# Constant products into unused PSUM banks in TensorE's idle stretches of a four-layer kernel

### Which function is being tuned?

```python
x = L0_attn_x                                                  # (1, 2048, 128)
x = x + _layernorm(_L0_attn_ref(_layernorm(x), ...))           # state-space layer, 32 heads, 16 chunks of 128 rows
x = x + _layernorm(_L0_ffn_ref(_layernorm(x), ...))            # gated MLP, 128 -> 512 -> 512 -> 512 -> 128
x = x + _layernorm(_L1_attn_ref(_layernorm(x), ...))           # causal attention, one head
x = x + _layernorm(_L1_ffn_ref(_layernorm(x), ...))            # 8 experts, each row goes to the argmax of x @ centroids.T
```

### Which lines change?

A helper `fill(bank, n)` issues n products on TensorE: the identity as the weights, 256 columns of constants as the moving operand, float32, into a PSUM bank that holds nothing at that moment. Nothing reads the results. 41 products in all are put at eleven places; in the last two steps of the state-space layer the order of the calls is written out, with a wait on the copy out of the bank that is filled, and in the routing a wait on the copy out of the bank `pi`.

```diff
+    def fill(self, bank, n):
+        for _ in range(n):
+            self.nc.tensor.matmul(bank[:, 0:2 * P], self.ident, self.const[:, 1:3, :].rearrange("p j d -> p (j d)"), start=True, stop=True)
...
             scores(0)
+            p.fill(p_y, 8)
             t.wait_ge(S("w_out_in"), 16)
...
-            for c in (NT - 2, NT - 1):
-                y_turn(c, c % 2)
-                y_multiply(c)
+            y_turn(NT - 2, 0)
+            y_multiply(NT - 2)
+            p.after(t, "b_turned_out", NT - 1)
+            p.fill(pt, 6)
+            y_turn(NT - 1, 1)
+            y_multiply(NT - 1)
...
                 for m in blocks:
 
+                    if isinstance(g, int) and g == 0 and m == 2:
+                        p.fill(ph[:, 0, :], 3)
                     t.wait_ge(S("d_gated"), hidden(g, m - 2))
...
+            p.fill(ph[:, 0, :], 2)
             turn(0)
+            p.fill(ph[:, 0, :], 2)
             t.wait_ge(S("weights_low"), 1)
             up(0, range(FB))
...
+                spare = pv[:, 1, :, :].rearrange("p j d -> p (j d)")
+                p.fill(spare, 2)
                 turn(0)
                 t.wait_ge(S("att_in"), 80)
                 for g in range(G):
+                    if g < 2:
+                        p.fill(spare, 3 + 2 * g)
                     if g < G - 1:
                         turn(g + 1)
...
+                t.wait_ge(S("iota_out"), 1)
+                p.fill(pi, 1)
                 t.wait_ge(S("one_hot"), 1)
...
+                p.fill(pi, 6)
                 t.wait_ge(S("tile_hot"), 1)
...
                 t.wait_ge(S("owners_ready"), 1)
+                p.fill(pd[:, 0, :], 3)
                 turn(0, 0)
                 turn(1, 1)
                 up(0, 0)
```

### What does the profiler show before the change?

The page is one execution under the profiler, slowest core; times in us unless marked ns, Lnnn a source line. Parts: engine busy times, 40 slices in busy tenths (PEclk is TensorE's granted clock), DMA queues, the critical chain, the costliest instruction groups (busy, mean ns, idle before and its releaser), DMA issues. The chain is left out here.

```text
span 647.6 us, 8305 instructions
## 1 busy us (share of the span) xinstructions
PE 515.9 (80%) x2607; PEld 415.6 (64%) x2607; DVE 403.1 (62%) x966; ACT 238.3 (37%) x562; POOL 269.1 (42%) x273
## 2 busy tenths in 40 slices
PE   3966716999999999577899999949879887397840
PEld 2633315888888787455688888726769787297740
DVE  4539986989889998575444625076932525654537
ACT  2772600131221322236422443333046646044433
POOL 0005740778787777346233353131001101267743
PEclk9988857999999999868999999968969995589995
DMA  7000010000000000050000000060000002111222
GB/s 251 2 0 0 0 41 1 2 0 1 1 1 2 0 1 1 1 161 2 0 2 0 0 0 0 1 266 0 1 1 2 1 1 67 45 43 54 52 80 82
DMA packets 17431, 18.86 MB, mean 29 GB/s; under 512 B 4240, under 2 KB 14608, under 8 KB 17008
## 3 DMA queue, kind: packets, MB, share of 16 engines
q1 hardware_dynamic: 15920, 15.36, 7.2%
q0 software_dynamic: 1472, 3.02, 1.7%
HBM read 14.77 MB, written 3.60 MB: 28 GB/s over the span
## 5 line engine op out<-in xcount | busy, mean ns | idle before, releaser
L818 PE MATMUL terms_psum<-x_scaled,scores 128*128 128x256 f32 x512 | 115.7, 380 | 1.2 <-DVE terms L912 1.2
L818 PEld LDWEIGHTS terms_psum<-x_scaled,scores 128*128 128x128 f32 x512 | 95.2, 191 | 13.1 <-issue 1.4
L690 POOL TENSOR_TENSOR x_scaled<-x_heads,source_scale 128x512 f32<-128x512 f32 x62 | 66.9, 1110 | 9.0 <-PEq L138 9.0
L271 POOL TENSOR_TENSOR x_res<-x_res,layer_out 128x128 f32<-128x128 f32 x48 | 22.8, 505 | 107.0 <-ACT layer_out L264 106.9
L1068 PE MATMUL hidden_psum<-hidden_high,mlp_weights_high 128*128 128x512 f32 x128 | 51.8, 404 | 6.7 <-ACT gelu_out L1139 2.6
L1068 PE MATMUL hidden_psum<-hidden_low,mlp_weights_high 128*128 128x512 f32 x128 | 50.4, 394 | 0.0
L1068 PE MATMUL hidden_psum<-hidden_high,mlp_weights_low 128*128 128x512 f32 x128 | 50.4, 394 | 0.0
L885 DVE TENSOR_TENSOR terms<-terms_psum,target_scale 128x768 f32<-128x768 f32 (+1 forms) x32 | 34.7, 1085 | 18.8 <-PE terms_psum L823 18.8
L690 DVE TENSOR_TENSOR x_scaled<-x_heads,scale_psum 128x512 f32<-128x512 f32 x75 | 46.0, 680 | 0.0
L681 POOL TENSOR_TENSOR terms<-terms 128x768 f32<-128x768 f32 x15 | 27.2, 1815 | 45.2 <-DVE terms L885 45.2
L1877 ACT ACTIVATE expert_hidden<-slot_up_psum,slot_vecs 128x128 f32<-128x128 f32 x92 | 26.3, 368 | 45.3 <-PE slot_up_psum L1836 45.3
(11 more groups left out here) (297 smaller groups left out, 1202.3 us busy)
## 6 DMA issues: line engine op xcount, KB each, us to landing
expert_w<-in_ew1T SPq DMA_DIRECT2D x1, 2048.0 KB, 7.8
expert_w<-in_ew2T SPq DMA_DIRECT2D x1, 2048.0 KB, 12.2
x_res<-in_L_attn_x SPq DMA_DIRECT2D x4, 256.0 KB, 3.9
level_mask<-in_level_masks SPq DMA_DIRECT2D x1, 1024.0 KB, 10.3
mlp_late_weights<-in_h1T SPq DMA_DIRECT2D x1, 1024.0 KB, 5.2
mlp_late_weights<-in_h2T SPq DMA_DIRECT2D x1, 1024.0 KB, 8.9
rows<-payload SPq DMA_DIRECT2D x2, 512.0 KB, 3.2
layer_out<-routed SPq DMA_DIRECT2D x4, 256.0 KB, 3.7
```

The costliest lines, as they stand in the source:

```text
L271: self.nc.gpsimd.tensor_tensor(self.x[:, c, :], self.x[:, c, :], self.ao[:, c, :], ALU.add).then_inc(self.sem("x_added"), 1)
L690: return engine.tensor_tensor(heads(xs[:, k, level, :]), heads(p.xb[:, c, :]), e, ALU.mult)
L818: nc.tensor.matmul(p_terms[:, l, :], gm[:, k, j, r, :], xs[:, k, j, r * DI:(r + 1) * DI], start=(n == 0), stop=(n == len(parts) - 1))
```

### What were the times without the change?

| what | value |
|---|---|
| time, median of 3 | 650.07 us |
| the profiled execution's own time | 649.43 us |
| its span in the profile | 647.6 us |
| TensorE (PE) busy | 515.9 us, 80% |
| VectorE (DVE) busy | 403.1 us, 62% |
| GpSimd (POOL) busy | 269.1 us, 42% |
| ScalarE (ACT) busy | 238.3 us, 37% |
| mean granted TensorE clock | 0.893 of full speed |

### What was expected?

TensorE, restarting at its lower clock after long waits, was taken to set the pace at stage starts. Terms summed to 11.6 us; about a quarter off left 9 us, hence 641 us, between 636 and 647.

### Faster or slower?

The edit hardly moved the run time (-0.38%).

The changed kernel takes 646.91 us (median of 22 runs, 643.40 to 650.82) against 649.61 us before (median of 22, 647.34 to 651.41); the ratio is 0.9962, with a 95% interval of 0.9946 to 0.9978. It is 2.7 us faster; 9 us were forecast. 646.91 us lies just inside the forecast's range of 636 to 647 us, at its slow end. The profiled execution is one of the short ones: 643.95 us, a span of 642.1 us, mean granted clock 0.92 for 0.893.

The account below looks back on a forecast made before the run.

Parts of the forecast that it names:

- MLP's first group: MLP: its first six products save 1.2 us and its second half 1.8 us by running at the upper clock.
- Stage starts run at the lower clock, and TensorE sets the pace there: State-space layer and other changed stage starts: after long waits TensorE restarts at 0.50, for 4 us in the state-space layer.
- the second half of the MLP's first group: MLP, from 286.10 after 2.31 us idle: 1.8 us saved by running at the upper clock.
- What stands behind the fills should run at the upper clock: All filled waits: the work after each fill runs fast, 11.6 us saved in sum before about a quarter is taken off.
- First chunk: State-space layer: first chunk, scores, state sums and turns go from 3.7 to 1.9 us, 1.8 saved.
- Attention: Attention: three turns and the second group's products save 2.3 us; the first group's projection products are hidden behind the norm.
- Last gated tile: State-space layer's last gated tile: 0.8 us saved by running at the upper clock.
- Numbering: Routing: the numbering, 3.58 us at the lower clock, saves 1.7 us.
- First expert products: Experts, after the routing: the first products save 1.5 us, though the experts' gathers may take a part back.
- The fills themselves lie off the path: All waits: 256-column fills cost about 0.9 or 0.45 us; the first wait's eight last at most 7 of 8 idle.
- the MLP's entrance: MLP: its turn saves 0.5 us by running at the upper clock.
- The strongest way to the other side: Attention and routing: slow fills outlast their waits, delay turns 2 us in all, save nothing: 652 us; chance of slower 0.04.

Follow-up runs that it names:

- the run that had no fill there: The changed kernel with only its last ten fill products (routing and experts) kept, the other 31 dropped: 648.96 us against 649.44 before, ratio 0.9991.

### Why was the prediction wrong: the clock was raised, but much of it was lost before it served the work?

**What set the time.** The change gained 2.7 us (649.61 to 646.91) for 9 forecast. The main cause: the fills ahead of the state-space layer's first chunk and of attention's turns, which were to bring 4.1 of the 11.6 us that the forecast summed, brought 0.15 and 0.02 us in the changed kernel. They end 1.84 us before the first chunk's work and 3.99 us before attention's third turn, and the clock that was up by then falls again as that work starts. At the first chunk the clock was 1.00 over the idle rest and 0.71, then 0.50 in the work, and the chunk took 20.63 us for 20.78 before. With 12 products, 0.16 us early, it took 18.99 us. With both that fill and the one ahead of attention's third turn lengthened the kernel took 643.62 us against 649.44 before, a gain of 5.8 us, and attention up to its scores took 26.85 us for 28.51. The gain is 3.1 us larger than the changed kernel's, and the two stages are 3.3 us shorter than in its trace. In attention it is not the number of products: with the same five begun 3 us later, attention saved 1.00 us up to its scores, where five early ones saved 0.02 us. At the first chunk number and reach were changed together only.

The gain that there is lies, by the traces, in the MLP's first group and what follows it, in the routing's numbering and in the last gated tile.

**Stage starts run at the lower clock, and TensorE sets the pace there: right where it was put to the test.** Where longer fills kept the clock up, 1.79 us of the 1.8 forecast came in the first chunk and 1.66 us of the 2.3 in attention. It did not hold for the second half of the MLP's first group: before the change, too, its first product took 0.51 us there, a length of the upper clock (0.80 us at the lower), and the clock fell about 1 us into the work. So the 1.8 us forecast for it were too many: from its start to the MLP's second turn it took 4.50 us before and 3.34 us in the changed kernel's first trace.

**What stands behind the fills should run at the upper clock: the step that failed.** The forecast saw that rests of 2 us remain, and took off a quarter of the whole sum for them; the terms of the first chunk and of attention were lost almost whole. In attention the wait was also longer than the one that the fill was sized for. Before, TensorE waited 3.14 us for the third turn; in the changed kernel the products ahead of that wait ran at the upper clock, TensorE was done with them 6.3 us before the third turn (427.79 to 434.11 us), and five products of 0.46 us each covered 2.3 of these. The wait before the change, on PE's timeline:

```profile
432.12 1.89 PE L1367 MATMUL v_psum<-w_v,att_xt 128*128 128x128 f32 x8
437.15 1.04 PE L1346 MATMUL att_xt_psum<-consts,att_xn 128*128 128x128 f32 x4 [3.14 <-DVE att_xn L293]
```

Term by term:

- First chunk, 1.8 forecast: 0.10 to 0.15 us in the four traces with eight products there, and 0.13 us in the run that had no fill there.
- Attention, 2.3 forecast: 0.02 us; 3.99 us of rest behind the last of its fills.
- Last gated tile, 0.8 forecast: 0.25 us, in every trace with its fill. The last output product took 0.71 us for 1.22, but the norm behind it, on VectorE, ended 4.06 us after that product's start, for 4.00 before.
- Numbering, 1.7 forecast: 0.65 to 1.09 us from there to the first slot, in six traces. The term was too large: in the three traces where the numbering was fast throughout it still took 2.34 us, for 3.58 before.
- First expert products, 1.5 forecast: 1.47 and 1.33 us in two traces of six, in the four others 0.40 to 0.49 us lost. The three products ahead of the first slot took 2.90 us, at the lower clock, in all six, and ended 0.00 to 0.09 us before the slot's turn; so an end right at the work is not enough by itself.
- MLP's first group, 3.0 forecast (1.2 and 1.8): 0.8 to 2.0 us in the five traces that had all the fills there. The same rest decides differently from execution to execution: 2.70 us lay between the fill and the second half in two traces, and the first product behind it was fast in one and slow in the other:

```profile
285.65 0.50 PE L1063 MATMUL w_psum<-mlp_xt_high,mlp_weights_high 128*128 128x512 f32 x1 [2.70 <-DVE hidden_high L1237]
```

```profile
283.98 0.80 PE L1063 MATMUL w_psum<-mlp_xt_high,mlp_weights_high 128*128 128x512 f32 x1 [2.70 <-DVE hidden_high L1237]
```

**The fills themselves lie off the path: wrong at one place.** Their price came out as forecast, 0.92 us a product at the lower clock and 0.46 at the upper. But TensorE comes to the MLP's block only 2.46 us after its last product; the two products there ran at the lower clock, 2.05 us, and the first turn came 0.95 or 0.96 us later in each of five traces, where 0.5 was to be saved. Without them it came on time, but the one trace of that had the second half of the first group slow; so whether they pay is open.

**What the forecast left out.** In four of those five traces the MLP's products after the second turn, where no fill stands, took 1.2 to 1.6 us less: the first hidden layer of the first group restarts after 2.2 us of waiting, at 0.50 before and at 1.00 in the changed kernel. In the fifth, with the same wait, it restarted at the lower clock as before. How the fills ahead bring this about is not shown. The stretch of that restart before (bounds and length in us; busy us and instructions of PE, PEld, DVE, ACT, POOL; granted clock; DMA share, GB/s):

```profile
300.80:304.00 3.20, 3.16 (x8) 2.48 (x9) 1.98 (x2) 0.57 (x1) 2.34 (x3) 0.50 0.00 0
```

And after:

```profile
299.30:303.00 3.70, 3.69 (x16) 3.06 (x17) 1.99 (x2) 1.16 (x2) 2.70 (x3) 1.00 0.00 0
```

Added up from the traces that have each fill, against the one trace before (means, gains positive): first chunk 0.15, tail 0.25, entrance -0.96, MLP first group 1.55, MLP rest 1.15, attention 0, numbering 0.9, experts 0.2, in all 3.2 us for the measured 2.7. So beside the first chunk and attention (4.0 us short) the forecast also lost at the MLP's entrance (1.5 short, with its sign turned), in the MLP's first group (1.5), at the experts (1.3), at the numbering (0.8) and at the last tile (0.55), while the 1.15 us of the MLP rest came unforeseen. The first trace alone shows 5.5 us and would have misled: it is one of the luckier executions.

**The strongest way to the other side** (fills that outlast their waits at the lower clock, 652 us) did not come about in attention, where the third turn came no later than before (16.75 us behind the MLP's end, 16.72 before), but the MLP's entrance is a small case of it.

The Trainium skill's "TensorE: Matmul & The Clock Gate", in its Part 1 on the clock gate, says that the interval by which the monitor behind the gate watches runs free and isn't reset when a kernel starts, so that the point at which the clock changes varies. The traces agree that this point varies: the same eight products ahead of the first chunk took 6.50 us in one execution of the changed kernel and 4.92 us in another.

### What carries over to other kernels?

Let a fill last until the work begins: read the idle time that is left behind it, not the idle time that it fills, and see whether the clock still stands at the upper level in the first 2 us of the work. At the two places where a fill was stretched to within 0.16 and 0.55 us of the work the whole stretch behind it ran fast; rests of about 2 to 3 us lost the clock at some places and in some executions, and kept it in others. Size the fill by the wait in the trace of the changed kernel, as faster work ahead of a wait makes it longer (3.14 us became 6.3 in attention). Be wary of a place where TensorE itself arrives late and the work is nearly due: at the lower clock the two products at the MLP's entrance delayed it by their 1.8 us less the 0.9 us of wait that was left. Where the clock's grant differs from execution to execution, take several traces of one program before a stage's gain is believed, and judge by medians of many runs.

### What did the runs show of the hardware that was not expected?

Ahead of the first chunk the clock did not fall in the wait but behind it: 1.00 over the idle 1.8 us, then 0.71 and 0.50 while TensorE is busy. Whoever reads the clock of the wait alone takes the fill for a success. A second execution of the same program, whose fill ended 3.42 us early, shows the same (bounds and length in us; busy us and instructions of PE, PEld, DVE, ACT, POOL; granted clock; DMA share, GB/s):

```profile
96.50:99.40 2.90, 2.90 (x13) 2.19 (x11) 2.90 (x3) 0.00 (x0) 2.71 (x2) 0.92 0.00 0
99.40:102.80 3.40, 0.01 (x1) 0.00 (x1) 3.17 (x3) 0.00 (x0) 0.00 (x0) 1.00 0.00 0
102.80:104.40 1.60, 1.57 (x7) 1.09 (x8) 0.00 (x0) 0.00 (x0) 0.00 (x0) 0.81 0.05 10
104.40:106.40 2.00, 2.00 (x7) 1.20 (x6) 1.19 (x1) 0.47 (x1) 0.00 (x0) 0.50 0.00 0
```

And a stretch that no fill touches moves the time by more than the change does: from attention's first score to the routing it took 85.21 us in the trace before and 81.81 us in one execution of the run without the routing fills, all of the difference behind the wait for the row maxima. The transposes and the first turned products there, before:

```profile
466.00:476.00 10.00, 4.72 (x22) 3.51 (x20) 6.14 (x18) 1.76 (x3) 0.00 (x0) 0.77 0.00 0
476.00:486.00 10.00, 9.08 (x50) 8.52 (x50) 2.59 (x12) 5.42 (x9) 0.00 (x0) 0.72 0.01 2
```

And without the routing fills, where the same work lies 3 us earlier:

```profile
466.00:476.00 10.00, 5.26 (x28) 4.41 (x29) 2.98 (x12) 4.61 (x8) 0.00 (x0) 0.83 0.01 2
476.00:486.00 10.00, 10.00 (x80) 9.57 (x79) 2.60 (x12) 4.32 (x9) 0.00 (x0) 1.00 0.00 0
```

0.77 and 0.72 there, 0.83 and 1.00 here. Such stretches may be part of the spread of 643.4 to 650.8 us of the changed kernel, but that isn't shown: its own two traces have 85.18 and 85.24 us here.
